# Depthwise convolution stage: rows of three phases interleaved over the partitions, and the next sample's factors one channel earlier

**Profiler page.** One profiled execution on the slowest core, in us unless ns is written; L12 is line 12 of the kernel. 1 busy time (PEld: TensorE's weight loads), 2 busy tenths in 40 slices (PEclk: granted clock), 3 DMA queues, 4 the chain that ended last, 5 costly groups with the idle time before them and its releaser, 6 DMA issues. The chain is left out here.

```text
span 7827.9 us, 116173 instructions
## 1 busy us (share of the span) xinstructions
PE 6532.3 (83%) x37856; PEld 4610.7 (59%) x37856; DVE 5714.4 (73%) x11641; ACT 4376.9 (56%) x7334; POOL 326.6 (4%) x275
## 2 busy tenths in 40 slices
PE   5999999999999898599999578888888888624998
PEld 2555555555555555477777467667666766623444
DVE  8999999999999996477666566656655656366666
ACT  4998888898989899122222245545545545201221
POOL 0000000000000000100000000000000000000111
PEclk9999999999999999699999788888888889767999
DMA  1122221111111111666666666666666667399999
GB/s 81 72 80 81 82 82 72 73 72 73 72 73 73 73 54 53 200 204 207 202 205 206 177 164 167 163 154 166 164 155 166 157 155 168 89 320 286 350 350 339
DMA packets 821590, 1190.25 MB, mean 152 GB/s; under 512 B 204692, under 2 KB 661764, under 8 KB 807988
## 3 DMA queue, kind: packets, MB, share of 16 engines
q1 hardware_dynamic: 754998, 931.27, 40.1%
q10 hardware_dynamic: 47104, 142.37, 6.7%
q0 software_dynamic: 18944, 110.24, 3.5%
HBM read 723.33 MB, written 460.39 MB: 151 GB/s over the span
## 5 line engine op out<-in xcount | busy, mean ns | idle before, releaser
L462 PE MATMUL a_PS<-a_H,a_band 128*128 128x448 f32 x5120 | 2122.6, 570 | 270.5 <-DVE a_H L564 186.3
L462 PEld LDWEIGHTS a_PS<-a_H,a_band 128*128 128x128 f32 x5120 | 992.5, 200 | 1243.7 <-issue 1021.9
L1301 PE MATMUL d_PS<-d_N,d_Bd 128*128 128x304 f32 (+1 forms) x4096 | 1209.4, 453 | 407.3 <-DVE d_X L1475 334.3
L1475 DVE SCALAR_TENSOR_TENSOR d_X<-d_PS,d_X 64x304 f32<-64x304 f32 (+3 forms) x2048 | 919.1, 449 | 707.8 <-DMA tmp_x<-d_X 354.0
L1301 PEld LDWEIGHTS d_PS<-d_N,d_Bd 128*128 128x128 f32 x4096 | 853.3, 215 | 693.7 <-issue 376.5
L377 ACT ACTIVATE a_L<-a_PS,a_eps 128x896 f32<-128x896 f32 x1024 | 1023.8, 1000 | 298.9 <-PE a_PS L462 297.8
L1398 ACT ACTIVATE d_N<-d_X,d_cf 128x37 f32<-128x37 f32 (+1 forms) x1536 | 701.1, 529 | 590.8 <-issue 192.8
L386 ACT ACTIVATE a_X<-a_L,a_alp 128x224 f32<-128x224 f32 x1024 | 819.4, 801 | 16.2 <-DVE a_L L573 16.2
L1152 DVE SCALAR_TENSOR_TENSOR c_XO<-c_PS,c_XC 128x192 f32<-128x192 f32 (+2 forms) x1504 | 444.5, 425 | 308.3 <-PE c_PS L1019 308.2
L571 DVE TENSOR_TENSOR a_L<-a_L 128x1792 f32<-128x1792 f32 x256 | 517.1, 2020 | 183.6 <-ACT a_L L377 183.6
L1646 DVE TENSOR_TENSOR e_OUT<-e_PS,e_X 112x228 f32<-112x228 f32 x1024 | 423.9, 546 | 222.1 <-PE e_PS L1600 165.6
(11 more groups left out here) (191 smaller groups left out, 8273.8 us busy)
## 6 DMA issues: line engine op xcount, KB each, us to landing
d_X<-tmp_x SPq DMA_DIRECT2D x768, 187.0 KB
a_X<-in_x SPq DMA_DIRECT2D x32, 3584.0 KB, 11.7
c_XC<-tmp_x SPq DMA_DIRECT2D x224, 512.0 KB, 4.5
tmp_x<-d_X SPq DMA_DIRECT2D x768, 133.6 KB, 4.2
tmp_x<-c_XO SPq DMA_DIRECT2D x192, 532.0 KB, 5.1
d_XR<-tmp_x ACTq DMA_DIRECT2D x256, 399.0 KB, 6.3
e_X<-tmp_x SPq DMA_DIRECT2D x128, 798.0 KB, 15.7
tmp_x<-a_X SPq DMA_DIRECT2D x32, 3136.0 KB, 11.6
```

What stands on the lines that cost most here:

```text
L462: last = pe.matmul(PS[:, 2 * (j % 2) + k, 0:2 * W], band[:, pos, :], Hb[:, u % 2, level, y1:y1 + HALF, :].rearrange("p y c -> p (y c)"), s ...
L1301: last = pe.matmul(PS[:, 2 * (c % 2) + k, 0:(b1 - b0) * NY], Bd[:, c * 2 + s, :], N2[:, c % 4, b0:b1, s:s + NY], start=(s == 0), stop=(s = ...
L1475: last = dve.scalar_tensor_tensor(out=X3[rows, cg % 2, b0:b1, k, 0:NY - h], in0=conv[:, :, h:], scalar=0.0, in1=X2[rows, cg % 4, b0:b1, k, ...
```

**Timings so far.**

| What | Value |
|---|---|
| Median of three runs | 7810.88 us (7792.96 to 7814.19) |
| Profiled execution, its own time | 7829.41 us |
| Its span | 7827.9 us |
| TensorE busy over the span | 6532.3 us (83%) |
| VectorE busy over the span | 5714.4 us (73%) |
| Landing of one store of x3 (133.6 KB), median | 4.2 us |

**Task.**

```python
def _L2_conv_ref(x, W, b):
    y = lax.conv_general_dilated(x, W, window_strides=(1, 1), padding='SAME',
                                 dimension_numbers=('NHWC', 'HWIO', 'NHWC'), feature_group_count=C)
    return jax.nn.relu(y + b) * SIGMA ** 2          # 7x7 taps, SIGMA = 1.5
...
x = x + _L0_conv_ref(_gn(x), ...)     # pass_fractal
x = x + _L1_conv_ref(_gn(x), ...)     # mix_modes, pass_spectral
x = x + _L2_conv_ref(_gn(x), L2_conv_W, L2_conv_b)     # pass_conv
x = x + _L3_conv_ref(_gn(x), ...)     # its forward transform lies in pass_conv, the rest in mix_modes and pass_inverse
```

**Change tried.** Partition 64·(ph // 3) + 21·(ph % 3) + r held row r of phase ph; now 64·(ph // 3) + 3·r + ph % 3 holds it. Each load and store of a phase then has a partition step of 3, and the masks and the banded matrices are made to the same order on the host. The number, the sizes and the order of the DMAs, matmuls and vector operations stay. Besides, VectorE makes the next sample's factors at channel 29, between norm_rim of channel 31 and add of channel 29, instead of at channel 30, and so before it takes the variance of the previous sample.

```diff
-    def first_of(ph):
-        return (P // 2) * (ph // 3) + HR * (ph % 3)
+    def rows_of(ph, first, n):
+        start = (P // 2) * (ph // 3) + 3 * first + ph % 3
+        return slice(start, start + 3 * n - 2, 3)
...
                 for ph in range(NP):
-                    sp.dma_start(X2[first_of(ph):first_of(ph) + HR, cg % 4].rearrange("r b c y -> r b (c y)"),
+                    sp.dma_start(X2[rows_of(ph, 0, HR), cg % 4].rearrange("r b c y -> r b (c y)"),
                                  blocks[e, ph, :, :, cg * CG * NY:(cg + 1) * CG * NY]).then_inc(x2in[cg % 4], 16)
...
                 for ph in range(NP):
-                    rows = slice(first_of(ph) + PADR, first_of(ph) + PADR + RB)
+                    rows = rows_of(ph, PADR, RB)
                     sp.dma_start(d["x3"][e, :, cg, ph].rearrange("(b r) c y -> r b (c y)", r=RB),
                                  X3[rows, cg % 2].rearrange("r b c y -> r b (c y)")).then_inc(x3out[cg % 2], 16)
...
                     if c + 2 < C:
                         norm_rim(e, c + 2)
-                    elif more:
-                        if c + 2 == C:
+                        if c + 3 == C and more:
                             dve.wait_ge(sem["n2_ready"], e * C + C)
                             factors(e + 1)
+                    elif more:
                         norm_rim(e + 1, c + 2 - C)
                     add(e, c)
...
         for pout in range(NP):
-            rows_out = (P // 2) * (pout // 3) + HR * (pout % 3) + m
+            rows_out = (P // 2) * (pout // 3) + 3 * m + pout % 3
...
-                        bands[rows_in + dx - 3, :, s, rows_out] = w2[dx, dy][None]
+                        bands[rows_in + 3 * (dx - 3), :, s, rows_out] = w2[dx, dy][None]
```

More of the change, by code:

```diff
@@ L1716, in tables @@
     for ph in range(NP):
-        first = (P // 2) * (ph // 3) + HR * (ph % 3)
-        row[first:first + HR], phase[first:first + HR] = np.arange(HR), ph
+        mine = (P // 2) * (ph // 3) + 3 * np.arange(HR) + ph % 3
+        row[mine], phase[mine] = np.arange(HR), ph
     block = np.arange(NB)[None, :] * RB - PADR + row[:, None]
@@ L1791 @@
     for pin in range(NP):
-        rows_in = (P // 2) * (pin // 3) + HR * (pin % 3) + m
+        rows_in = (P // 2) * (pin // 3) + 3 * m + pin % 3
         for pout in range(NP):
-            rows_out = (P // 2) * (pout // 3) + HR * (pout % 3) + m
+            rows_out = (P // 2) * (pout // 3) + 3 * m + pout % 3
             for s in range(2):
```

**After the run.** Change in run time: -1.8%.

| What | Before | After |
|---|---|---|
| Median of four runs | 7804.18 us | 7662.12 us (7653.63 to 7681.60) |
| Ratio | | 0.9821, 95% interval 0.9805 to 0.9837 |
| Span of the profiled execution | 7827.9 us | 7661.9 us |
| TensorE busy over the span | 6532.3 us | 6444.6 us |
| VectorE busy over the span | 5714.4 us | 5716.2 us |

The kernel is 142 us faster. VectorE did the same work in the same time; what went is waiting, and 88 us of TensorE's busy time although the number of matmuls is the same (37856): the same matmuls ran at a higher clock.

What follows compares the result with a forecast made beforehand. No engine was taken as full: in the convolution stage VectorE's add waits for stores, TensorE behind it. Earlier factors (45 us) and interleaving (60 us) sum to 105 us less, 7705 us, range 7560 to 7790 us.

Steps and rivals of the forecast that it cites:

- The factors delay ScalarE: Change of sample: VectorE's 2.3 us of factors idle ScalarE 7.86 us, its late copy idles TensorE 2.59 us; earlier factors avoid this.
- 2.6 us at each of 15 changes: Changes of sample: moving the factors one channel earlier saves 39 us, say 45 us if TensorE's next 32 matmuls run faster.
- Interleaving shortens the six stores of a group: Convolution stage: crowded stores come nearer 5.52 us, 1.5 us off each of VectorE's 80 waits, 120 us; half counted, 60 us.
- The strongest way to the other side: Transfers of a half collide, stores usually take 9.36 us: 190 us more, less 39 us from factors, 7960 us; slower: chance 0.09.

**Why the prediction was right, and where its steps failed.**

The forecast was 7705 us in a range of 7560 to 7790 us; the kernel takes 7662.12 us instead of 7804.18 us, 142 us less where 105 us was forecast. The main cause is at the change of sample: a copy by ScalarE, late because its engine stood waiting for VectorE's factors, left TensorE idle, and TensorE's clock fell. With the factors moved alone the kernel took 7722.17 instead of 7814.38 us, 92 us less; with the rows interleaved alone 7753.97 us, 60 us less.

- *The factors delay ScalarE, ScalarE's copy delays TensorE by 2.59 us, and one channel earlier they cost nothing.* Right, and shown: with the factors left in place and only ScalarE's copy put ahead of the waiting normalization, the kernel took 7716.21 us, 98 us less, as much as by moving the factors. VectorE made the factors no earlier in that run.
- *That is worth 2.6 us at each of 15 changes, 39 us, or 45 us with a little more for slow matmuls.* The mis-sized term. It measured 92 us: the stretch at the change of sample fell from a mean of 29.3 to 22.5 us, 6.8 us at each of 14 changes, which is 95 us. At one change read in full, 7.80 us went: 2.59 us of idle time, and 5.14 us of matmuls that had been slower behind it, 2.45 us of it in the next 32 (6.13 instead of 3.68 us), 1.97 us in the eight after them and 0.72 us in another 32. The prediction saw the 6.13 us and gave it 6 us in all instead of about 2.5 us each time, and did not follow the slow clock into the next two groups. TensorE had been busy, at a granted clock of 1.00, until the gap of 2.59 us; for the matmuls behind it the granted clock was 0.50, the lower of its two levels, 1.2 instead of 2.4 GHz. Over the whole stretch it was 0.83, and is 1.00 now.
- The Trainium skill, on its page "TensorE: Matmul & The Clock Gate", section "What's actually happening", says that the engine's default is the gated clock and that activity lifts it. These traces agree in the direction: the clock is lower behind the gap, 1.00 where there is none.
- *Interleaving shortens the six stores of a group from crowded (up to 9.36 us in the queue) towards 5.52 us; half of 120 us, 60 us.* The size was met, 60 us, but by luck, for this step failed. The issue of six stores came no nearer to 5.52 us: over 4700 to 6300 us its mean was 6.6 us before and 7.2 us after. Nor do spread stores pay: with only the stores interleaved (and the factors moved) the kernel took 7706.83 us, no different by the intervals from the 7722.17 us with the factors alone; with only the loads interleaved it took 7659.35 us, as fast as with both. What the loads' spreading shortened is still the time of the stores: from the issue of the first of six until the last had landed it took 10.3 us with the loads spread, 10.8 us with neither and 11.0 us with only the stores spread. By an estimate, half a microsecond at each of the 128 groups is 64 us, about what was gained. Spread stores land sooner behind their issue, but their issue takes as much longer.
- Why spread loads help the stores stays open. The six stores of a group stand behind six loads in the same queue, which suggests that loads that finish sooner clear the way. But the six loads had landed sooner with either part spread, 14.1 us (loads) and 14.0 us (stores) after their first issue instead of 14.7 us with the factors alone. An order with the stores ahead was not tried.
- *The strongest way to the other side, strided rows that collide so that each of 80 waits grows by 2.4 us, 7960 us.* Not seen: with the rows interleaved alone the mean time of a packet in the queue fell from 40.4 to 35.9 ns. No row gave the 2.4 us; from the measured mean of 6.6 us to 9.36 us it would have been 2.8 us.
- Why neighbouring partitions are slower, no trace here shows. The Trainium skill's page "SBUF — State Buffer", section "Door 1: The DMA port swizzle", says that groups of four neighbouring partitions share a port and that a transfer's rate depends on how many ports it reaches. By it a load goes from 6 to 8 ports and a store from 4 or 5 to 8. The fall of the packet time, by 2.1 ns with the loads spread and by 2.7 ns with the stores spread, agrees; that the kernel's time followed the loads is not to be had from it.
- The Trainium skill's page "DMA: Bandwidth & Descriptors", section "Why a DMA increments its semaphore by 16 and not by 1", says that a transfer uses the largest number of DMA engines, up to 16, that divides its row count: 7 for 21 rows, 15 for 15. The trace of the kernel before agrees as far as it goes: its records of the semaphores, which tell of landings, hold 8 updates by DMA for each load and 16 for each store, one more than those numbers in either case. By that rule the loads would be the narrow place, which no run here tests.

**What to carry to other kernels.**

Where a short wait stops TensorE in an otherwise dense stretch, read how long the matmuls behind it take, group by group, until they are back at their usual time: here 2.6 us of idle time cost 7.8 us. When an engine works in order, look for a product that somebody waits for standing behind an instruction that waits for something else; changing the order of two steps on ScalarE was worth as much as moving the work that it waited for. And when a store is waited for, test the transfers ahead of it in its queue as well as the store itself.

**What the runs showed of the hardware.**

- A row step of 3 partitions changed the queue's time to issue one transfer. From 5000 to 6300 us the shortest, median and longest issue of one store took 327, 824 and 4190 ns before; with interleaved rows alone they took 871, 892 and 4062 ns. Loads went from 281, 945 and 4048 ns to 772, 827 and 4106 ns. The strided form had a higher minimum, and its median stood close to it.
- From 4700 to 6300 us the mean issue of six loads and six stores together was 14.1 us before and 14.6 us with the rows interleaved alone, though that kernel is 60 us faster: the gain came after the issue. From the first load's issue until the last store had landed the mean was 18.4 us before and 17.7 us with the rows alone. The median landing of a store went from 4.2 to 3.9 us (5000 to 6300 us).
